# Adaptive-norm block with experts: searching the selected tokens with small matmuls in column groups, all indices before the gathers

**Profiler page.** How to read it: one execution, slowest core, us unless ns; L and a number is a source line. 1 busy time by engine, 2 the same in 40 slices (tenths; PEclk the granted TensorE clock), 3 DMA queues, 4 the chain that set the end, 5 groups by cost and what they waited for, 6 DMA issues and landing times.

```text
span 1545.6 us, 43427 instructions
## 1 busy us (share of the span) xinstructions
PE 1455.7 (94%) x16150; PEld 1141.3 (74%) x16150; DVE 1201.0 (78%) x3707; ACT 1065.1 (69%) x2294; POOL 930.2 (60%) x1542
## 2 busy tenths in 40 slices
PE   6896999999999999999999999999997758999997
PEld 4552888888888888888888888888885547676675
DVE  6645999999999999999999999999966696223222
ACT  3444888988888888888898888888874771211211
POOL 3334787788777777788777887788793002334322
PEclk9996999999999999999999999999998857999999
DMA  6343223222222223223222223222344334334431
GB/s 224 123 155 128 62 65 93 75 67 63 77 88 72 64 66 93 75 67 89 77 89 72 64 66 96 73 66 63 115 140 135 91 116 137 100 89 122 131 78 22
DMA packets 90035, 142.50 MB, mean 92 GB/s; under 512 B 18032, under 2 KB 69632, under 8 KB 85728
## 3 DMA queue, kind: packets, MB, share of 16 engines
q1 hardware_dynamic: 82058, 128.70, 26.9%
q0 software_dynamic: 6464, 9.29, 3.2%
q10 hardware_dynamic: 1302, 1.74, 0.3%
HBM read 109.56 MB, written 30.15 MB: 90 GB/s over the span
## 4 chain that ended last, share of the span: by engine, by line
PE 75%; DVE 6%; ACT 3%; issue 3%; SPq 2%; DMA 2%; POOLq 0%; POOL 0%; DVEq 0%; ACTq 0%
PE turn_ps L827 26%; PE pv_ps L842 16%; PE score_ps L816 15%; PE bank L1285 7%; PE bank L1295 7%; DVE region_x L895 2%; SPq L169 1%; ACT region_c L862 1%; ACT region_x L867 1%; SPq L126 1%; PE bank L1197 1%; PE bank L1136 1%; DMA heads_out<-region_o 1%; DVE region_p L1463 1%; DMA inverse<-compact 1%
## 5 line engine op out<-in xcount | busy, mean ns | idle before, releaser
L816 PE MATMUL score_ps<-region_s 128*128 128x512 bf16 (+3 forms) x1280 | 405.9, 354 | 15.6 <-DVEq L880 10.8
L827 PE MATMUL turn_ps<-ident,region_a 128*128 128x128 f32 x2048 | 328.7, 274 | 2.9
L827 PE MATMUL turn_ps<-ident,region_x 128*128 128x128 f32 x2048 | 331.1, 274 | 0.0
L930 POOL TENSOR_SCALAR region_x<-region_x,maxima 128x1664 f32<-128x1664 f32 (+3 forms) x128 | 202.3, 1581 | 175.8 <-ACT region_x L867 172.4
L827 PEld LDWEIGHTS turn_ps<-ident,region_a 128*128 128x128 f32 x2048 | 255.0, 141 | 41.8 <-ACT region_c L862 10.2
L895 DVE CUSTOM_DVE_ANT_0 region_x<-score_ps,region_t,maxima 128x512 f32<-128x512 f32 (+1 forms) x416 | 269.0, 699 | 16.1 <-PE score_ps L816 16.1
L827 PEld LDWEIGHTS turn_ps<-ident,region_x 128*128 128x128 f32 x2048 | 253.7, 141 | 28.2 <-ACT region_o L862 6.5
L862 ACT ACTIVATE region_p<-turn_ps 128x512 f32<-128x512 f32 x384 | 224.1, 608 | 69.0 <-PE turn_ps L827 69.0
L862 ACT ACTIVATE region_o<-turn_ps 128x512 f32<-128x512 f32 x448 | 266.5, 618 | 0.2
L867 ACT ACTIVATE region_x<-region_x 128x384 f32<-128x384 f32 (+1 forms) x512 | 247.3, 508 | 3.9 <-DVE maxima L895 3.3
L895 DVE CUSTOM_DVE_ANT_0 region_a<-score_ps,region_t,maxima 128x512 f32<-128x512 f32 (+1 forms) x352 | 230.6, 694 | 18.0 <-PE score_ps L816 17.9
(11 more groups left out here) (220 smaller groups left out, 2452.5 us busy)
## 6 DMA issues: line engine op xcount, KB each, us to landing
region_t<-factor_rows SPq DMA_DIRECT2D x32, 1024.0 KB
region_x<-in_fc_t SPq DMA_DIRECT2D x16, 1024.0 KB, 8.5
region_s<-q_split SPq DMA_DIRECT2D x64, 192.0 KB
region_s<-k_split SPq DMA_DIRECT2D x64, 192.0 KB
q_split<-region_o SPq DMA_DIRECT2D x16, 384.0 KB, 2.7
k_split<-region_t SPq DMA_DIRECT2D x16, 384.0 KB, 2.6
heads_out<-region_o SPq DMA_DIRECT2D x254, 17.0 KB
region_x<-in_x SPq DMA_DIRECT2D x4, 1024.0 KB, 15.5
```

The lines of the kernel that those rows point to most:

```text
L816: nc.tensor.matmul(score_ps[:, j % SB, 0:(hi - lo) * P], stacks[:, b, 0, t * P:(t + 1) * P], stacks[:, b, 1, lo * P:hi * P], start=True, s ...
L827: last = nc.tensor.transpose(turn_ps[:, (h * NR + j) % TB, q * P:(q + 1) * P], rows[t][:, k * P:(k + 1) * P], ident[:, :])
L930: nc.gpsimd.tensor_scalar(row, row, maxima[:, 4, n:n + 1], 1.0, ALU.add, ALU.mult).then_inc(shifted_pool, 1)
```

**Starting point.**

- time, median of 3 runs: 1547.54 us (1546.9 to 1552.03)
- profiled execution: 1547.5 us, span 1545.6 us
- PE busy: 1455.7 us (94%)
- DVE busy: 1201.0 us (78%)
- search matmuls L1233: 64, from 1277.4 to 1305.0 us
- first matmul of expert 0 (L1285): 1310.60 us
- from one expert to the next: 28.4 us

**Reference program.**

```
h = layernorm(x) * (1 + ca) + sa                 # x: 2 x 2048 x 256; modulation from c
x = x + ga * attention(h)                        # 16 heads, causal, distance weights
h = layernorm(x) * (1 + cb) + sb
scores = softmax(h @ gate_w.T)                   # 4096 tokens, 8 experts
vals, idx = top_k(scores.T, 512)                 # every expert picks 512 tokens
y = layernorm(h[idx]) * ln_w + ln_b
o = (gelu(y @ fc1.T + b1) @ fc2.T + b2) * vals
x = x + gb * h.at[idx].add(o)                    # f32
```

**Modification.** Each search matmul becomes four, one for each expert of the half, with 32 columns of weights and 32 moving columns each; they write to four groups of 32 partitions, so that only the blocks that are used are computed. The result of a half is 128 x 32 instead of 128 x 128, and the two operations on the indices shrink with it. On TensorE the second half's search comes whole behind the first, with one base pair behind each half, and both spreads follow, ahead of the nine base pairs that are left. On VectorE the additions of the base pairs move behind and between the one-hot rows and the indices, and the indices of all eight experts are stored at once. The first gather now waits for the indices of all eight experts.

```diff
--- before.py
+++ after.py
@@ -1001,7 +1001,7 @@
         h2_ps = proj_ps
         base_ps = [bank[i][:, :].rearrange("p (t d) -> p t d", d=D) for i in (2, 3, 0, 1, 4)]
         PAIRS, PB = NT // 2, len(base_ps)
-        found_ps = [bank[i][:, 0:P].rearrange("p (q s r) -> p q s r", q=QE, s=2) for i in (5, 7)]
+        found_ps = [bank[i][:, 0:2 * HIGH].rearrange("p (s r) -> p s r", s=2) for i in (5, 7)]
         spread_ps = bank[6][:, P:2 * P].rearrange("p (a q r) -> p a q r", q=QE, a=QA)
         y_ps, fc1_ps, fc2_ps = bank[0:2], bank[2:4], bank[4:6]
 
@@ -1041,7 +1041,7 @@
         token_of = region_s[:, :].bitcast(BF16).rearrange("p (s r q c) -> p s r q c", r=HIGH, s=2, q=P // LOW)
         row_f = st.enter_context(nc.sbuf_tensor("row_f", [P, 1], F32))
         warm = st.enter_context(nc.sbuf_tensor("warm", [P, 1], F32))
-        idx_f = region_t[:, 3840:3840 + E * HIGH].rearrange("p (a q r) -> p a q r", q=QE, r=HIGH)
+        idx_f = region_t[:, 3840:3840 + QA * HIGH].rearrange("p (a r) -> p a r", a=QA)
 
         def own(a):
             return slice(a * NT, (a + 1) * NT)
@@ -1230,34 +1230,31 @@
 
             def find(a, t):
                 c = a * NT + t
-                last = nc.tensor.matmul(found_ps[a].rearrange("p q s r -> p (q s r)"), low_hot[:, :, :, c].rearrange("p q r -> p (q r)"),
-                                        token_of[:, :, :, :, c].rearrange("p s r q -> p q (s r)"), start=(t == 0), stop=(t == NT - 1))
+                for q in range(QE):
+                    last = nc.tensor.matmul(found_ps[a][q * LOW:(q + 1) * LOW, :, :].rearrange("p s r -> p (s r)"), low_hot[:, q, :, c],
+                                            token_of[:, :, :, q, c].rearrange("p s r -> p (s r)"), start=(t == 0), stop=(t == NT - 1))
                 if t == NT - 1:
                     last.then_inc(tokens_mm, 1)
 
-            def spread_indices(a):
-                pe.wait_ge(tokens_done, a + 1)
-                for q in range(QE):
-                    last = nc.tensor.matmul(spread_ps[:, a, q, :], spread_ident[:, q, :, :].rearrange("p j l -> p (j l)"),
-                                            idx_f[:, a, q, :], start=True, stop=True)
+            def spread_indices():
+                pe.wait_ge(tokens_done, QA)
+                pe.wait_ge(scaled_ident, B * KC + QE)
+                for a in range(QA):
+                    for q in range(QE):
+                        last = nc.tensor.matmul(spread_ps[:, a, q, :], spread_ident[:, q, :, :].rearrange("p j l -> p (j l)"),
+                                                idx_f[:, a, :], start=True, stop=True)
                 last.then_inc(idx_spread, 1)
 
             pe.wait_ge(onehot_done[0], 3)
             for t in range(NT):
                 find(0, t)
+            gate_pair(PB)
             pe.wait_ge(onehot_done[1], 3)
-            for t in range(4):
+            for t in range(NT):
                 find(1, t)
-            pe.wait_ge(scaled_ident, B * KC + QE)
-            spread_indices(0)
-
-            pair = PB
-            for t in range(4, NT):
-                find(1, t)
-                if t % 3 == 0 and pair < PAIRS:
-                    gate_pair(pair)
-                    pair += 1
-            for p in range(pair, PAIRS):
+            gate_pair(PB + 1)
+            spread_indices()
+            for p in range(PB + 2, PAIRS):
                 gate_pair(p)
 
             def turn_first():
@@ -1298,7 +1295,6 @@
 
             pe.wait_ge(base_done, PAIRS)
             turn_first()
-            spread_indices(1)
             for e in range(E):
                 expert(e)
 
@@ -1506,46 +1502,60 @@
             nc.vector.tensor_copy(high.rearrange("p q (a t) -> p q a t", a=QA), place_i[:, 1, :].rearrange("p (t a q) -> p q a t", a=QA, q=QE))
             step(nc.vector.tensor_scalar_add(low.rearrange("p q (a t) -> p q a t", a=QA),
                                              place_i[:, 2, :].rearrange("p (t a q) -> p q a t", a=QA, q=QE), 1.0))
-            for a in range(QA):
+            def add_base(p):
+                dve.wait_ge(base_mm, p + 1)
+                pair = xs[:, 2 * p:2 * p + 2, :]
+                nc.vector.tensor_tensor(pair, pair, base_ps[p % PB], ALU.add).then_inc(base_done, 1)
+
+            def high_ones(a):
                 for r in range(HIGH):
                     last = nc.vector.tensor_scalar(high_hot[:, r, :, own(a)], high[:, :, own(a)], float(r + 1), None, ALU.is_equal)
                 last.then_inc(high_done, 1)
+
+            def with_tiles(a):
                 dve.wait_ge(high_done, a + 1)
                 dve.wait_ge(row_copied, 2)
                 nc.vector.tensor_tensor(token_of[:, 0, :, :, own(a)], high_hot[:, :, :, own(a)],
                                         tile_q[:, :, own(a)].unsqueeze(1).to_broadcast([P, HIGH, QE, NT]), ALU.mult).then_inc(onehot_done[a], 1)
+
+            def low_ones(a):
                 for r in range(LOW):
                     last = nc.vector.tensor_scalar(low_hot[:, :, r, own(a)], low[:, :, own(a)], float(r + 1), None, ALU.is_equal)
                 last.then_inc(onehot_done[a], 1)
 
-            def add_base(p):
-                dve.wait_ge(base_mm, p + 1)
-                pair = xs[:, 2 * p:2 * p + 2, :]
-                nc.vector.tensor_tensor(pair, pair, base_ps[p % PB], ALU.add).then_inc(base_done, 1)
-
-            for p in range(PB):
-                add_base(p)
-
             def indices(a):
                 dve.wait_ge(tokens_mm, a + 1)
-                step(nc.vector.tensor_scalar(idx_f[:, a, :, :], found_ps[a][:, :, 0, :], float(P), None, ALU.mult))
-                nc.vector.tensor_tensor(idx_f[:, a, :, :], idx_f[:, a, :, :], found_ps[a][:, :, 1, :], ALU.add).then_inc(tokens_done, 1)
-
-            def save_indices(a):
-                experts = slice(a * QE, (a + 1) * QE)
-                dve.wait_ge(idx_spread, a + 1)
+                step(nc.vector.tensor_scalar(idx_f[:, a, :], found_ps[a][:, 0, :], float(P), None, ALU.mult))
+                nc.vector.tensor_tensor(idx_f[:, a, :], idx_f[:, a, :], found_ps[a][:, 1, :], ALU.add).then_inc(tokens_done, 1)
+
+            def save_indices():
+                dve.wait_ge(idx_spread, 1)
                 for j in range(QE):
                     mine = slice(j * LOW, (j + 1) * LOW)
-                    nc.vector.tensor_copy(idx_all[mine, experts, :], spread_ps[mine, a, :, j * EC:(j + 1) * EC]).then_inc(idx_done, 1)
-                dve.wait_ge(idx_done, QE * (a + 1))
-                nc.vector.tensor_scalar(sides[:, 0, experts, :], idx_all[:, experts, :], float(N), None, ALU.is_lt)
-                step(nc.vector.tensor_scalar(sides[:, 1, experts, :], idx_all[:, experts, :], float(N), None, ALU.is_ge))
-
-            indices(0)
-            save_indices(0)
-            for p in range(PB, PAIRS):
+                    nc.vector.tensor_copy(idx_all[mine, :, :].rearrange("p (a q) c -> p a q c", a=QA),
+                                          spread_ps[mine, :, :, j * EC:(j + 1) * EC]).then_inc(idx_done, 1)
+
+            def split_sides():
+                dve.wait_ge(idx_done, QE)
+                nc.vector.tensor_scalar(sides[:, 0, :, :], idx_all[:, :, :], float(N), None, ALU.is_lt)
+                step(nc.vector.tensor_scalar(sides[:, 1, :, :], idx_all[:, :, :], float(N), None, ALU.is_ge))
+
+            high_ones(0)
+            with_tiles(0)
+            low_ones(0)
+
+            add_base(0)
+            high_ones(1)
+            with_tiles(1)
+            low_ones(1)
+            add_base(1)
+            for a in range(QA):
+                indices(a)
+            add_base(2)
+            save_indices()
+            split_sides()
+            for p in range(3, PAIRS):
                 add_base(p)
-            indices(1)
 
             def normed_in(e, i):
                 for k in range(KC):
@@ -1582,7 +1592,6 @@
                     nc.vector.tensor_tensor(o_sb[:, i, c, :], o_sb[:, i, c, :], gw[:, c, :], ALU.mult).then_inc(o_done, 1)
 
             normed_in(0, 0)
-            save_indices(1)
             for e in range(E):
                 expert(e)
 
@@ -1602,8 +1611,6 @@
 
             def gather(e):
                 i = e % 2
-                if e == QE:
-                    pool.wait_ge(idx_done, E)
                 if e >= 2:
                     pool.wait_ge(y_turned, KC * (e - 1))
                     pool.wait_ge(kept_done, e - 1)
```

**After the run.** About level: a run takes 0.21% less time than it did.

The changed kernel takes 1547.05 us, the median of 20 runs (1543.89 to 1551.11), against 1550.51 us for 20 runs of the kernel before (1546.9 to 1554.97): a ratio of 0.9979, 95% interval 0.9971 to 0.9987, or 3.3 us less (2.0 to 4.5). The profiled execution took 1549.07 us, its span 1547.2 us.

The account below looks back on a forecast made before the run. The prediction took the end of the base pairs, with their last add, as the bound; searches, spreads and nine pairs summed to a first expert 0.6 us sooner. It forecast 1546 us, range 1539 to 1552.

Parts of the forecast that it names:

- a sum in which the first expert starts 0.6 us sooner: From searches to the last add: pairs end at 1306.6, the add at 1307.3, against 1307.90 before.
- The mechanism: At the first expert: only the pairs' end or the first gather's landing can move the program's end; eight experts keep their length.
- A step of the search between 0.12 and 0.24 us, taken as 0.18: In each half's search: four small matmuls per tile cost 0.18 us, 5.8 us a half; at 0.12, 3 us sooner.
- The second half follows the first without a gap: On TensorE: first half ends at 1283.2, a pair at 1284.9, second half at 1290.7, with no wait counted.
- Both spreads at half clock, 3.7 us: Behind the searches and their two pairs: two spreads of 1.86 us each at half clock, ending at 1296.1.
- Three pairs at half clock and six at full behind the spreads, 10.5 us: Nine pairs behind the spreads: three at 1.71 us, six at 0.89, the clock doubling some 5 us after pairs begin.
- The gather of the first expert not in the way: At the first expert: first issue some 1297.9, four issues 1.25 us apart, landing near 1305, before the last add at 1307.3.
- A clock that rises during the searches would bring up to 8 us: In the searches: if the clock rises there, the first expert starts up to 8 us sooner.
- The way to slower: In the searches: small matmuls at 61 ns, 7.8 us a half, expert 4 us later, 1551.6 us; slower overall given 0.12.

**Why the prediction was right, and where its sum was off.**

The prediction was no change beyond 0.3%, 1546 us, from a sum in which the first expert starts 0.6 us sooner. It came out at 0.9979 (0.9971 to 0.9987), 3.3 us less (2.0 to 4.5), within the bound and the range; in the traces the first expert starts 2.6 us sooner. The mechanism held: the end of the pairs, with the last addition behind it, sets the start of the experts, and the 235 us from there on stayed as they were but for a slow stretch in one execution. The number owes something to luck. The sum by itself gives 1546.9, 1547.5 less 0.6, and the 1547.5, a median of three runs, lay 3 us under the 1550.51 of the twenty. Inside the sum, searches taken 3.4 us too long were partly made up by 2.1 us that it left out: 1.5 us of waiting for VectorE and 0.6 in the two pairs behind the searches (2.0 us each instead of 1.71). With the spreads 0.5 and the other pairs 0.2 us shorter than taken, this is the step from 0.6 to 2.6 us.

The main cause: splitting the search into small matmuls in four column groups takes some 8 us of TensorE's time away, but only where they stand in blocks and nothing else holds TensorE up, and only 2.6 us of it reaches the first expert. Four kernels show it, by the time from the transposes of the places to the first expert's first matmul. Large matmuls in the old order: 41.91 us. Small matmuls in the old order, three steps ahead of each base pair: 42.86, time ratio 1.0013. Large matmuls in the new order: 46.55, ratio 1.0032. Both: 39.33, ratio 0.9979. With the small matmuls and the old order, but the second half's last 28 steps taken together ahead of the pairs, the start came at 38.48 and the ratio at 0.9974. So the order gives the small matmuls their blocks; the order by itself costs, and the indices of all eight experts at once are not needed (stored by halves, with both searches in front, 37.78 us). In the old order the first half's search was a block already and brought nothing there: TensorE waited 2.13 us for the second half's one-hot rows and 2.96 for additions and indices instead, and the first spread began 18.57 us behind the transposes of the places, 18.42 before.

Why the second half needs a block: between the pairs, twelve small matmuls and a pair took 1.58 us a round at full clock, where 0.38 and 0.89 us in blocks make 1.27; before, three large search matmuls and a pair took 1.63. Changing between the column groups and the full width, twice a round, ate what the small matmuls saved. Which part of the change costs it is not shown: at full width the next pair's first weight load began 0.21 us ahead of its matmul, under the search matmul, and behind the small ones only with its matmul. The Trainium skill, TensorEngine Tiling (Array Packing), in Tiling Modes, Key Properties, says that changing the tiling mode drains TensorE; the 0.31 us a round and the late weight load agree with that, but no run tells a drain from a load that comes late for another reason.

Where the whole change's saved time went, on TensorE from the first search step to the end of the last pair, 29.7 us before and 27.1 after:

- The searches: 16.4 us before (9.38 for the first 36, 0.25 for each of the other 28), 8.1 after: 8.3 less.
- The pairs 5 to 15: 11.2 us before, 14.3 after, 3.1 more, since more of them run at a granted clock of 0.50 (a pair 1.7 to 2.0 us instead of 0.89). Some 0.35 us of it is a wait for an addition, ahead of the second of the nine pairs.
- The spreads: 1.86 us before (the second stood in a lull behind), 3.24 for both after: 1.4 more.
- Waiting for VectorE: 0.3 us before, 1.5 after, for the second half's one-hot rows: 1.2 more.

8.3 less 3.1, 1.4 and 1.2 is the 2.6 us that the start moved.

Point by point:

- A step of the search between 0.12 and 0.24 us, taken as 0.18: this term was mis-sized. It took 0.127 us (4.05 us for 32). For 0.12 us the prediction named a start 3 us sooner; by its own sum it would be 4.4 us, and 4.0 with 0.127. The scale was taken from the gate's matmuls at half clock (61 ns), but a small search matmul took 31.6 ns at a granted clock of 0.50 and of 1.00 alike. The profile before could have warned of it: the large search matmul took 0.26 us at 0.50 (9.38 us for 36) and 0.25 at 1.00 (0.74 for three). The Trainium skill, TensorE: Matmul & The Clock Gate, Part 1, gives about 25 ns between matmul starts as a floor however few the columns. Here the trace agrees on the mean only: 31.6 ns, a weight load each, is above it, but single starts, in different column groups, lie as near as 1 to 3 ns. Why the clock does not matter to the search matmuls, small or large, stays open.
- The second half follows the first without a gap: wrong. TensorE waited 1.5 us for VectorE's one-hot rows, with one base addition now ahead of them that took 1.72 us instead of 0.69.
- Both spreads at half clock, 3.7 us: 3.24 to 3.43.
- Three pairs at half clock and six at full behind the spreads, 10.5 us: 10.3 in this trace. The clock's moment is not fixed, though: with the second half in one block and the pairs behind it, one pair of eleven ran at half clock.
- The gather of the first expert not in the way: right, but narrowly. The transposes at 1307.8 were released by the last addition, yet the last of the four gathers landed at 1308.2, some 0.3 us ahead of the transposes of its rows; the profile before had ten microseconds to spare there. By an estimate from these times, pairs shorter by more than 0.3 us behind the spreads would have left the expert waiting for the gather.
- A clock that rises during the searches would bring up to 8 us: not so. With matmuls added ahead of both searches the clock was 1.00 in the second search and the spreads; the searches were no shorter, the spreads took 1.86 us instead of 3.43, TensorE then waited 0.97 us for an addition, and the clock was at half for the next pairs. The start came 1.0 us sooner, but in another execution of the changed order, with nothing added ahead of the searches, it came 0.75 us sooner too.
- The way to slower (small matmuls at 61 ns, 1551.6 us) did not happen, as they took 31.6 ns.

What stays open: why the clock came up at different moments in executions of the same order, and whether the slow first matmuls of the first expert in the profiled execution after (15.67 us for 32 instead of 13.97) are more than chance. They did not come back in two other kernels in which TensorE stood idle for the same 1.56 us ahead of that expert, and filling that time gave a ratio, 0.9971, that can't be told from 0.9979.

**What to carry to other kernels.**

In this kernel small matmuls in column groups paid only in blocks of their own; between full-width matmuls, the changes of width took back about as much as they saved. When a search shrinks, look first at what it hid or was hidden by: here 8.3 us off TensorE moved the next stage by 2.6, the rest going to pairs and spreads at half clock and to a wait for VectorE. Test the parts of a combined change one by one, since here one of the two parts alone brought nothing and the other made the kernel slower. And compare more than one trace before a microsecond is put down to a cause: two executions of the same order differed by 0.75 us here.

**What the runs showed of the hardware that was not expected.**

- VectorE's additions that read one PSUM bank were slowed while small matmuls in column groups wrote another: 1.72, 1.81 and 1.80 us in three kernels, 0.70 beside large search matmuls, 0.69 beside pairs; five of them took 5.62 us instead of 3.04. Whether it is the reading of PSUM or another port isn't shown; operations on the one-hot rows, which stay in SBUF, took 1.71 to 1.84 us for 16 in either case.
- 128 small matmuls (32 columns of weights, 32 moving) took 4.06 us at a granted clock of 0.50 and 4.04 at 1.00; a large search matmul took 0.26 us at 0.50 and 0.25 at 1.00.
- One change to column groups and back, at a granted clock of 1.00, cost about 0.31 us beyond the work itself.
- A gather took 4.7 to 5.7 us from the start of its issue to its landing while the DMA engines were 89% busy (1298.5 to 1308.2), and 2.9 to 3.8 us at 58% before the change (1290.7 to 1297.5); that the one slows the other is not shown by itself.
